# One transformer kernel, four stages: cosformer by key with a table by distance on 64-row tiles, cross 1 on the context itself, a new order of causal scores, and larger sigmoid steps

### Which function is being tuned?

```python
Qp, Kp = relu(x @ Wq + bq), relu(x @ Wk + bk)          # 16 heads of 64
Qc, Qs, Kc, Ks = Qp * cosw, Qp * sinw, Kp * cosw, Kp * sinw
S_cos += Kc[:, None] * v[None, :];  S_sin += Ks[:, None] * v[None, :]
z_cos += Kc;  z_sin += Ks
num = Qc @ S_cos + Qs @ S_sin
den = maximum(sum(Qc * z_cos + Qs * z_sin), 1e-6)
out = (num / den) @ Wo + bo
```

```python
q, k, v = h @ Wq, ctx @ Wk, ctx @ Wv
x = x + softmax(q @ k.T / sqrt(128)) @ v
```

### What does the change do?

Layer 3 is written anew. Two heads are taken at a time, on rows 0 to 63 and 64 to 127. VectorE multiplies each tile of scores with a table of 128 keys by 1024 distances while moving it to SBUF; the table's first 128 columns are zero below the diagonal. The values are now TensorE's weights and the 512 columns of weighted scores are what it moves. GpSimd adds up the weighted scores, TensorE sums them over the keys, VectorE inverts the sums, TensorE spreads them over 64 rows, and each pair of heads is projected and added to X.

Layer 4 is written anew too. Wk is multiplied into the query, so the context in SBUF serves as keys; values are made into SBUF; queries are taken in two halves, the second half's maxima beside the first half's scores; GpSimd adds up the exponentials. `constants()` of the cosformer makes the table, and `queries`, `keys`, `output` each take banks 4 and 5, as `add_up` and `spread_out` do.

In layer 0 the score tiles are issued two by two. In layer 7 ScalarE's steps take four and three banks in turn, not three and three, and one accumulator bank stands in place of two.

```diff
     for b in range(8):
         ms = m_of[b + 1] if b < 7 else []
         n = len(s_of[b])
-        for x, u in enumerate(s_of[b]):
-            if x < n - 3:
-                plan += [("maxima", m) for m in ms[len(ms) * x // (n - 3):len(ms) * (x + 1) // (n - 3)]]
-            if x == n - 2 and b < 7:
+        for x in range(0, n, 2):
+            if x < n - 2:
+                plan += [("maxima", m) for m in ms[len(ms) * x // (n - 2):len(ms) * (x + 2) // (n - 2)]]
+            elif b < 7:
                 plan.append(("turn", b + 1))
-            plan.append(("scores", u))
+            plan += [("scores", s_of[b][x]), ("scores", s_of[b][x + 1])]
     diagonals_m = [n for n, u in enumerate(maxima_units) if u[5]]
     diagonals_s = [n for n, u in enumerate(score_units) if u[5]]
     last_unit = [max(s_of[b]) for b in range(8)]
...
                 scores(n, u % 3)
-                while 2 * done + 1 <= n - 2:
+                while n % 2 == 1 and 2 * done + 1 <= n - 2:
...
-    U = -(-4 * T // 3)
+    first = lambda u: 7 * (u // 2) + 4 * (u % 2)
+    unit_of = lambda i: 2 * (i // 7) + (i % 7 >= 4)
+    U = unit_of(4 * T - 1) + 1
...
-    Pr = k.tile(stack, "Pr", [128, 18, HALF])
+    Pr = k.tile(stack, "Pr", [128, 21, HALF])
...
-            for i in range(3 * u, min(3 * u + 3, 4 * T)):
+            for i in range(first(u), min(first(u + 1), 4 * T)):
...
-                mm = nc.tensor.matmul(ps[:, 3 * (u % 2) + i % 3, :], lhsT=Kp[head(a), p % 3, kt * 128:(kt + 1) * 128], rhs=Q[head(a), p, HALVES[half]], start=True, stop=True)
+                mm = nc.tensor.matmul(ps[:, i % 7, :], lhsT=Kp[head(a), p % 3, kt * 128:(kt + 1) * 128], rhs=Q[head(a), p, HALVES[half]], start=True, stop=True)
...
-                if p >= 2:
-                    nc.tensor.wait_ge(*out_copied.at(p - 1))
-                nc.tensor.matmul(ps[:, 6 + p % 2, :], lhsT=zero_row[:, 0:128], rhs=zero_row[:], start=True, stop=True, skip_group_check=True)
-            nc.tensor.wait_ge(*sigmoid_done.at((4 * t + 3) // 3 + 1))
+                if p:
+                    nc.tensor.wait_ge(*out_copied.at(p))
...
-            slot = 3 * u % 18
-            nc.scalar.activation(Pr[:, slot:slot + n, :].rearrange("p a n -> p (a n)"), ps[:, 3 * (u % 2):3 * (u % 2) + n, :].rearrange("p a n -> p (a n)"),
+                nc.scalar.wait_ge(*weighed.at((first(u) + n - 1 - 21) // 4 + 1))
+            slot, bank = first(u) % 21, first(u) % 7
+            nc.scalar.activation(Pr[:, slot:slot + n, :].rearrange("p a n -> p (a n)"), ps[:, bank:bank + n, :].rearrange("p a n -> p (a n)"),
```

More of the change, by code:

```diff
@@ L663, in ffn_experts @@
     experts_dve()
[L666 to L706, removed]
 def values_by_token(k, h, w, heads, dv, V, after):
@@ L736, in values_by_token @@
     return values.at(TOK_TILES * n)
[L739 to L769, removed]
@@ new lines, in cosformer, with constants @@
+    zero_row = k.tile(stack, "zero_row", [1, HALF], BF16)
+    head = lambda a: slice(64 * a, 64 * a + 64)
+    units = [(0, kt) for kt in range(4)] + [(1, kt) for kt in range(8)]
+    N = P * PER
+    def unit(n):
+        c, kt = units[n % PER]
+        q = max(HALF * c, 128 * kt)
+        return n // PER, c, kt, q, HALF * (c + 1) - q
+    def constants():
+        p = nc.gpsimd
+        p.memset(one_row[:], 0.0)
+        p.memset(spread[:], 0.0)
+        p.memset(ones[:], 1.0)
+        p.memset(zero_row[:], 0.0).then_inc(*made.up())
+        p.wait_ge(*made.at(1))
+        for c in range(2):
+            for a in range(2):
+                at = 32 * (2 * c + a)
+                p.memset(spread[at:at + 1, c, head(a)], 1.0)
+        p.wait_ge(*table_in.dmas(1))
+        for row in (0, 64):
+            copied = p.tensor_copy(one_row[row:row + 1, :], cs[row:row + 1, 0:128])
+        copied.then_inc(*made.up())
+        for half, sl in enumerate(HALVES):
+            nc.tensor.wait_ge(*made.at(2))
[4 more added lines that the diff above has]
+        p.affine_select(out=table[:, 0:128], in_=table[:, 0:128], compare_op=ALU.is_ge, fill=0.0, base=0, pattern=[[1, 128]], channel_multiplier=-1).then_inc(*table_set.up())
@@ new lines, in cosformer, with pe, queries, keys @@
+    constants()
+    normed = layer_norm(k, X, h, tmp)
+    def pe():
+        taken = {0: normed[1], 2: normed[1], 4: normed[0]}
+        def take(b, when_free):
+            nc.tensor.wait_ge(*taken[b])
+            taken[b] = when_free
+        def queries(p):
+            take(4, q_set.at(p + 1))
+            for half, sl in enumerate(HALVES):
+                mm = nc.tensor.matmul(ps[:, 4 + half, :], lhsT=wq[:, p * 128:(p + 1) * 128], rhs=h[:, sl], start=True, stop=True)
+            mm.then_inc(*qk_mm.up())
+        def keys(p):
+            b = 4
+            if p:
+                take(4, k_set.at(p + 1))
+            else:
+                b = 6
+                nc.tensor.wait_ge(*table_scaled.at(1))
+            for half, sl in enumerate(HALVES):
+                mm = nc.tensor.matmul(ps[:, b + half, :], lhsT=wk[:, p * 128:(p + 1) * 128], rhs=h[:, sl], start=True, stop=True)
+            mm.then_inc(*qk_mm.up())
+        def values(i, b):
+            c, j = i // 4, 2 * (i % 4)
+            take(b, value_set.at(i + 1))
+            for x in range(2):
+                mm = nc.tensor.matmul(ps[:, b + x, :], lhsT=h[:, (j + x) * 128:(j + x + 1) * 128], rhs=wv[:, c * HALF:(c + 1) * HALF], start=True, stop=True)
+            mm.then_inc(*value_mm.up())
+        def scores(n):
+            p, c, kt, q, width = unit(n)
[4 more added lines that the diff above has]
+            take(b, weighted.at(n + 1))
+            for a in range(2):
+                mm = nc.tensor.matmul(ps[:, b + a, 0:width], lhsT=K[head(a), p % 2, kt * 128:(kt + 1) * 128], rhs=Q[head(a), p % 2, q:q + width], start=True, stop=True)
+            mm.then_inc(*scored.up())
+        def products(n):
+            p, c, kt, q, width = unit(n)
+            if kt == 0:
+                if p:
+                    nc.tensor.wait_ge(*acc_copied.at(2 * p - 1 + c))
+                nc.tensor.matmul(ps[:, 6 + c, :], lhsT=zero_row[:, 0:128], rhs=zero_row[:], start=True, stop=True, skip_group_check=True)
+            nc.tensor.wait_ge(*weighted.at(n + 1))
+            if n == 0 or n == PER * P // 2:
+                nc.tensor.wait_ge(*value_set.at(4 if n == 0 else 8))
+            for a in range(2):
+                at = p * 128 + 64 * a
+                mm = nc.tensor.matmul(ps[head(a), 6 + c, q - HALF * c:HALF], lhsT=V[:, kt, at:at + 64], rhs=Pr[:, n % 6, a, 0:width], start=False, stop=True, skip_group_check=True)
+            mm.then_inc(*weighed.up())
+        def add_up(p):
+            take(4, sums_step.at(5 * p + 1))
+            nc.tensor.wait_ge(*summed.at(PER * (p + 1)))
+            for c in range(2):
+                for a in range(2):
+                    at = 32 * (2 * c + a)
+                    mm = nc.tensor.matmul(ps[at:at + 32, 4, :], lhsT=ones[:], rhs=Ps[:, p % 2, c, a, :], start=True, stop=True)
+            mm.then_inc(*sums_mm.up())
+        def spread_out(p):
+            take(4, scaled.at(p + 1))
+            nc.tensor.wait_ge(*sums_step.at(5 * p + 5))
+            for c in range(2):
+                mm = nc.tensor.matmul(ps[:, 4 + c, :], lhsT=spread[:, c, :], rhs=sums[:], start=True, stop=True)
+            mm.then_inc(*spread_mm.up())
+        def output(p):
+            take(4, x_added.at(p + 1))
+            nc.tensor.wait_ge(*scaled.at(p + 1))
+            for half in range(2):
+                mm = nc.tensor.matmul(ps[:, 4 + half, :], lhsT=wo[:, p, :], rhs=Ur[:, p % 2, half, :], start=True, stop=True)
+            mm.then_inc(*out_mm.up())
+        nc.tensor.wait_ge(*arrived.all())
+        nc.tensor.wait_ge(*normed[0])
+        nc.tensor.wait_ge(*normed[1])
+        queries(0)
+        keys(0)
+        for i in range(4):
+            values(i, 2 * (i % 2))
+        for n in range(N):
+            p, u = n // PER, n % PER
+            scores(n)
+            if p + 1 < P and u == 0:
[18 more added lines that the diff above has]
+        output(P - 1)
@@ new lines, in act, with copy_out, relate @@
+    def act():
+        def copy_out(p, c):
+            nc.scalar.wait_ge(*weighed.at(PER * p + (4 if c == 0 else PER)))
+            if p >= 2:
+                nc.scalar.wait_ge(*out_mm.at(p - 1))
+            nc.scalar.copy(Ur[:, p % 2, c, :], ps[:, 6 + c, :]).then_inc(*acc_copied.up())
+        def relate(p, x, dst, bias, b, sig):
+            nc.scalar.wait_ge(*qk_mm.at(2 * p + x + 1))
+            if p >= 2:
+                nc.scalar.wait_ge(*scored.at(PER * (p - 1)))
+            nc.scalar.activation(dst[:, p % 2, :], ps[:, b:b + 2, :].rearrange("p a n -> p (a n)"), ACT.Relu, bias=bias[:, p:p + 1]).then_inc(*sig.up())
+        nc.scalar.wait_ge(*arrived.all())
+        relate(0, 0, Q, bq, 4, q_set)
+        relate(0, 1, K, bk, 6, k_set)
+        for p in range(P):
+            if p + 1 < P:
+                relate(p + 1, 0, Q, bq, 4, q_set)
+            if p:
```

(23 more changed lines are left out.)

961 lines of the change are left out of this document (186 added, 775 removed).

### What does the profiler show before the change?

How to read it: one execution, slowest core, us unless ns; L and a number is a source line. 1 busy time by engine, 2 the same in 40 slices (tenths; PEclk the granted TensorE clock), 3 DMA queues, 4 the chain that set the end, 5 groups by cost and what they waited for, 6 DMA issues and landing times. The chain is left out here.

```text
span 6632.2 us, 72209 instructions
## 1 busy us (share of the span) xinstructions
PE 5589.4 (84%) x28734; PEld 1898.4 (29%) x28749; DVE 3190.2 (48%) x4058; ACT 3158.4 (48%) x3282; POOL 1927.5 (29%) x928
## 2 busy tenths in 40 slices
PE   6759998999999999889869559999885388888879
PEld 2213333333333333246624221111242011111123
DVE  6575455555545552124363340000136889998713
ACT  3214444444444445422202239999412067777752
POOL 1007787878778789700000000000000000000000
PEclk7759999999999999999989779999698589999979
DMA  1000000000000000000021030000012100000001
GB/s 39 13 0 1 1 1 1 1 1 1 1 1 1 1 1 1 18 13 7 16 88 36 18 105 17 9 17 2 10 35 92 37 7 12 10 10 10 2 18 32
DMA packets 90077, 113.73 MB, mean 17 GB/s; under 512 B 22782, under 2 KB 66152, under 8 KB 88140
## 3 DMA queue, kind: packets, MB, share of 16 engines
q1 hardware_dynamic: 89740, 109.10, 5.2%
HBM read 73.77 MB, written 35.30 MB: 16 GB/s over the span
## 5 line engine op out<-in xcount | busy, mean ns | idle before, releaser
L2827 DVE TENSOR_REDUCE red<-ps 128x2 f32<-128x1024 f32 (+1 forms) x832 | 976.9, 1182 | 967.6 <-PE ps L2645 965.5
L2764 ACT ACTIVATE Pr<-ps,key_bias 128x1024 f32<-128x1024 f32 x816 | 897.5, 1114 | 1114.1 <-PE ps L2660 1113.6
L2884 POOL TENSOR_TENSOR Ps<-Ps,Pr 128x1024 f32<-128x1024 f32 x400 | 944.2, 2361 | 321.0 <-ACT Pr L2764 321.0
L3320 DVE TENSOR_REDUCE red<-ps 128x2 f32<-128x1024 f32 (+2 forms) x1102 | 961.5, 926 | 81.0 <-PE ps L3235 67.7
L2893 POOL TENSOR_TENSOR Ps<-Ps,Pr 128x1024 f32<-128x1024 f32 x400 | 948.2, 2371 | 32.7 <-ACT Pr L2764 32.7
L492 POOL MEMSET sel<- 16x2048 f32 (+1 forms) x2 | 2.7, 1368 | 3244.2 <-POOLq L89 3244.2
L3298 ACT ACTIVATE Pr<-ps 128x1024 f32<-128x1024 f32 x816 | 786.3, 1021 | 228.2 <-PE ps L3245 227.4
L2658 PE MATMUL ps<-Q,Kr 64*128 64x512 f32 x3264 | 852.8, 601 | 0.0
L2677 PE MATMUL ps<-Pr,Vc 128*64 128x512 f32 x3264 | 789.8, 605 | 0.0
L3421 ACT ACTIVATE Pr<-ps 128x1536 f32<-128x1536 f32 x544 | 732.7, 1495 | 3.9 <-PE ps L3387 3.5
L3235 PE MATMUL ps<-Kp,Q 52*128 52x512 bf16 (+1 forms) x1664 | 450.3, 410 | 225.1 <-DVE red L3320 149.0
(11 more groups left out here) (567 smaller groups left out, 5626.9 us busy)
## 6 DMA issues: line engine op xcount, KB each, us to landing
L_dram_K<-parts SPq DMA_DIRECT2D x26, 384.0 KB, 2.7
Kp<-L_dram_K SPq DMA_DIRECT2D x16, 624.0 KB
L_dram_K<-parts SPq DMA_DIRECT2D x26, 256.0 KB, 2.3
Kp<-L_dram_K SPq DMA_DIRECT2D x16, 416.0 KB
w<-L_ffn_experts_w_dram SPq DMA_DIRECT2D x24, 256.0 KB, 3.0
L_dram_V<-Vt SPq DMA_DIRECT2D x13, 258.0 KB, 3.1
Vc<-L_dram_V SPq DMA_DIRECT2D x13, 258.0 KB, 2.6
ctx<-ctx_dram SPq DMA_DIRECT2D x13, 256.0 KB, 5.8
```

What stands on the lines that cost most here:

```text
L2764: nc.scalar.activation(Pr[:, t % 4, half].rearrange("p a n -> p (a n)"), ps[:, 2 * half:2 * half + 2, :].rearrange("p a n -> p (a n)"), AC ...
L2827: nc.vector.tensor_reduce(red[:, g % 2, q, :], ps[:, maxima_bank(g, q):maxima_bank(g, q) + 2, 0:ctx.keys_in(g % C)], AX, ALU.max).then_inc ...
L2884: nc.gpsimd.tensor_tensor(into, into, src, ALU.add).then_inc(*summed0.up())
L3320: nc.vector.tensor_reduce(red_flat[:, g % 2, first:first + n], ps[:, b:b + n, 0:ctx.keys_in(g % C)], AX, ALU.max).then_inc(*reduced.up())
```

### How long did it take before?

| what | before |
|---|---|
| median of 3 runs | 6629.19 us (6628.73 to 6637.26) |
| the profiled execution's own time | 6633.89 us |
| its span | 6632.2 us |
| TensorE (PE) busy | 5589.4 us, 84% |
| VectorE (DVE) busy | 3190.2 us, 48% |
| ScalarE (ACT) busy | 3158.4 us, 48% |
| GpSimd (POOL) busy | 1927.5 us, 29% |
| cosformer, layer 3 | 2888 to 3296 us of the span |
| cross 1, layer 4 | 3296 to 3700 us |
| layer 7, its heads | 3943 to 4680 us |
| layer 0, its blocks | 62 to 265 us |

### Faster or slower?

Faster: a run takes 3.5% less time than it did.

The changed kernel takes 6391.89 us, the median of 4 runs (6390.76 to 6410.22), beside 6629.9 us before (median of 4, 6628.73 to 6637.26): a ratio of 0.9645, 95% interval 0.9626 to 0.9664, 238 us less. The profiled execution of the changed kernel was its longest: 6410.22 us, with a span of 6408.4 us.

What follows compares the result with a forecast made beforehand. In each of four stages TensorE or one other engine was taken to set the pace. From 6629 us, the cosformer's 141, cross 1's 121, the sigmoid stage's 8 and the causal scores' 5 came off: 6354 us, range 6295 to 6430.

Steps and rivals of the forecast that it cites:

- TensorE sets the pace in both loops: Cosformer heads and cross 1: TensorE sets the pace; before the change it was busy 328.79 of 336 us in the heads.
- 64-row heads run side by side: Cosformer scores: two 64-row heads, four records of 512 columns, take 0.86 us, as long as one product.
- GpSimd's adding: Cosformer pairs: 2371 ns for 1024 columns, some 20 us a pair, staying just hidden.
- Cross 1: Layer 4 without DRAM detours, separate key and value stage and half the maxima pipeline: 283 us after 404, 121 less.
- The sigmoid stage: Layer 7, bound by ScalarE: 78 of 544 instructions go at 0.1 us each, some 8 us less.
- the size of a pair of heads: Cosformer: 23.5 us of TensorE's work plus 5 us of waits, 28.5 us a pair, 228 for eight pairs.
- The waits for VectorE: Cosformer: the single bank pair shared by projections, sums, spreading and output makes TensorE wait an estimated 5 us a pair.
- the 23.5 us of TensorE's columns: Cosformer pair: scores and products 15.4 us, projections 3.4, spreading 1.7, output 1.7, sums and zeroing 1.3.
- The width of 0.86 us: Cosformer pair: cost of 512 columns for two heads, read from another layer's rows; nine for scores, nine for products.
- The ends of the cosformer layer: Layer 3 outside its pairs: 27 us ahead and 12 behind, making 267 us for the layer instead of 408.
- Layer 0's 5 us: Causal scores placed in fours let more row tiles overlap, 5 us less.
- The rival: TensorE at half clock through both new loops: pairs 376 us, cross 1's loop 432, near 6718 us; chance of slower 0.02.

### Why was the prediction right and where it was not?

The forecast was 6354 us, with a range of 6295 to 6430, and 6391.89 us was measured. It was 38 us too low, 14% of the gain that it promised.

**The main cause.** 238 us went. Layer 3 gives 96 us of them (97 with the old cosformer alone put back), layer 4 gives 124 (126 in the trace with the old cross 1 alone put back), layer 7 gives 7.6; the last 10 are not placed. In the cosformer TensorE's work went away: it was busy 328.79 us over the heads and is busy 222.85 us now, as two heads share its rows and columns. With both heads' scores on the same 64 rows the layer took 377.7 us, with them side by side 312.4, so 65 of the 96 us hang on that alone, some 54 as time of the scores and some 11 through the clock; the other 31 were not taken apart. Before, a head took 21.0 us, so two took 42; a pair now takes 33.5. In cross 1 the loop of scores and products is as long as before, 222 us for 220. The gain lies outside it, mostly ahead of it, where the old code made keys and values, sent them through DRAM and found the maxima of all queries: 57 us where there were 184. 64 of these 127 us are work of TensorE that went away, and 63 are time in which it stood idle. Which of these parts gave how much was not tested.

**That TensorE sets the pace in both loops, and that 64-row heads run side by side,** was right. GpSimd's adding, put at 20 us a pair and hidden, was busy 152.62 us over the eight pairs, 19.1 each, and ended none of TensorE's three waits. Four records of 512 columns hold it 1.05 us side by side and 1.91 us one after the other. The Trainium skill says in "TensorE: Matmul & The Clock Gate", Part 3: Packing small matmuls — row/col tiling, that small products at different tile positions run concurrently in one array; this trace agrees.

**Cross 1** was to take 283 us and took 279.2. Norm and query took 20.1 us (20 expected), the first half's maxima 30.2 (33), the loop 222 (216 and 6 of waits). Its loop goes at TensorE's rate: from 3459.90 to 3463.76, one unit of two key tiles, 3.86 us, with ScalarE and GpSimd beneath. The timeline of all engines shows it:

```profile
3459.90 1.88 PE L1922 MATMUL ps<-Q,ctx 128*128 128x512 f32 x4
...
3461.61 0.60 PE L1927 MATMUL ps<-Qa,ones 128*128 128x512 bf16 x2
...
3462.05 1.88 PE L1935 MATMUL ps<-Pr,V 128*128 128x512 f32 x4
3462.25 1.02 ACT L1994 ACTIVATE Pr<-ps 128x1024 f32<-128x1024 f32 x1 [2.84 <-PE ps L1927]
...
3463.35 2.35 POOL L2013 TENSOR_TENSOR Ps<-Ps,Pr 128x1024 f32<-128x1024 f32 x1 [1.52 <-ACT Pr L1994]
3463.76 1.88 PE L1922 MATMUL ps<-Q,ctx 128*128 128x512 f32 x4
```

**The sigmoid stage** was to give 8 us for 78 steps fewer at 0.1 us each. There are 77 fewer, ScalarE was busy 6.5 us less, 0.08 each, and the layer gave 7.6.

**The step that failed is the size of a pair of heads,** 28.5 us expected and 33.51 measured at full clock. It had two terms. The waits for VectorE in the two banks that projections, sums, spreading and output share were put at 5 us and are 6.1: 1.7 before the spreading, 1.9 before the output, 2.5 before the queries. And the 23.5 us of TensorE's columns left out what it costs to go from one kind of product to the next: 0.17 us each, 22 times a pair, 3.8 us. With the products issued one by one there are 31 changes, and again 0.17 us each. The width of 0.86 us had been read from a place where 64-row scores are followed by products on the same 64 rows; the change to and from 128 rows, or to 64 columns, was not in it. That it is the kind of tile and not any turn from one group to the next is seen in cross 1's loop, where all tiles are 128x128: its unit of eight f32 records and two bf16 ones takes 3.86 us, which is the columns alone. The Trainium skill names a reason in "TensorEngine Tiling (Array Packing)", Tiling Modes, Key Properties: "Changing tiling mode (not just tile) drains the TensorE". The trace agrees as to the time, with 1.05 us for scores before another kind of product and 0.86 in the old trace before the same kind.

**A third term was not in the forecast's sum: clock lost behind the waits.** At full clock a pair takes 33.5 us, but of the five spacings traced from one spreading to the next with projections between them three are 35.0 to 35.2, and there a product right behind a wait ran at half of the clock (one output took 3.46 us, otherwise 1.96). With the steps that share the two banks moved by one or two places, so that the waits fall from 6.1 to 1.9 us a pair, the granted clock over the pairs is 1.00 and every spacing is 29.6 us; the layer is 25.6 us shorter with the same work. Over the five spacings 24.5 us went, 19.7 as shorter pairs and 4.8 as clock. It is not the sum of the waits that counts: with the products issued one by one the three waits made 4.0 us a pair in place of 6.1, but the one before the queries stayed at 2.46 us, and a clock of 0.96 was granted over the pairs, less than the 0.98 of the changed kernel. In the kernel that kept its clock the waits of these pairs were 0.75 to 0.82 us. Which of the waits costs the clock was not tested.

**The ends of the cosformer layer** were put at 27 us ahead of the pairs and 12 behind, and took 33.4 and 18.5. Ahead, TensorE makes the table before the norm. It waits for the table's rows and starts 4.4 us after the layer's first load, after 5.51 us of idle time:

```profile
2896.58 0.61 POOL L744 COPY one_row<-cs 1x128 f32<-1x128 f32 x2 [2.06 <-DMA cs<-cosformer_table_dram]
...
2897.24 3.45 PE L748 MATMUL ps<-cs,one_row 128*128 128x512 f32 x4 [5.51 <-POOL one_row L744]
...
2900.53 1.88 PE L104 MATMUL ps<-X,mean 128*128 128x512 f32 x4
```

The norm's first product (L104) starts at 2900.53, 7.7 us after the layer, where it started 0.04 us after it before. Behind, sums, reciprocals, spreading, scaling and output follow one another, at a granted clock of 0.72.

**Layer 0's 5 us** are open: with its old order alone put back the kernel took 0.9649 of the time of the kernel before, beside 0.9645 for the changed one, and the intervals overlap.

The misses of layer 3 add up to 45 us (32.5 in the pairs, of which the first and the last lack some of these steps and are shorter, 6.4 ahead, 6.5 behind) and cross 1 gives 4 of them back; the remaining 4 are within the spread of the runs. The rival, half clock through both loops, came true in small part only: 0.98 and 1.00 were granted in them.

### What carries over to other kernels?

When heads are put side by side on TensorE, count not only the columns but also the changes between kinds of tiles; here each cost 0.17 us, as much as some 400 columns of bf16 or 100 of f32. Where one engine's in-order queue passes a buffer to another and back, give each hand-over one unit of slack: the same work, moved by one or two steps, took 29.6 us a pair for 33.5. A wait on TensorE may cost twice, in itself and in the clock of what follows; here the second part was 4.8 us of 24.5.

### What did the runs show of the hardware that was not expected?

- Issuing the products one by one added 9 changes of tile kind a pair (1.6 us), took 2.1 us of waits away and brought 1.57 us of half clock back, and the kernel's time stayed the same, 6391.6 for 6391.9 us. Only the trace shows that these are three effects.
- The end of one and the same layer 0 varies by 16 us between executions of kernels that have it in common (266.4 to 282.2 us), along with the granted clock in its window from 62 to 265 us (0.84 in the shortest, 0.74 in the longest).
- Putting both heads on the same rows added work to TensorE and shortened its waits by 0.9 us a pair, and still the granted clock fell, from 0.97 to 0.93: 6.8 us a pair are the scores, and some 11 us of the layer's 65 are clock.
